# Later pick-up of the softmax guards, single weight loads, rounds of four units and an early start of the last block, in an eight-core attention and feed-forward layer

### What is the reference?

```python
# x: 8 x 2048 x 1024; 16 heads of 64
def attn(x):
    xn = (x - mean(x)) / sqrt(var(x) + 1e-5) * gamma
    q, k, v = xn @ Wq, *split(xn @ Wkv)            # to heads
    q = rotary(q) * 64 ** -0.5
    kt = einsum('bhnd,hde->bhne', rotary(k), W_bilinear)
    attn = softmax(einsum('bhid,bhjd->bhij', q, kt))
    return (attn @ v) @ Wo                         # heads joined

def ffn(x):
    x_prev = concatenate([0, x[:, :-1, :]])        # x one row earlier
    xr = mu_r * x + (1 - mu_r) * x_prev
    xk = mu_k * x + (1 - mu_k) * x_prev
    r = sigmoid(xr @ W_r.T)
    return r * (square(relu(xk @ W_k.T)) @ W_v.T)

x = layernorm(x + attn(x))
out = layernorm(x + ffn(x))
```

### What was edited?

- The job "ch" is split: "nd" sends the maxima to DRAM and back (SyncE), "ch" takes them up on VectorE and GpSimd, and is placed several jobs later in the plan. The first key guard is therefore taken up a quad later, and so on.
- Of the four weight loads that were issued together at job "ffn", one stays there; the other three are issued one by one among the first output tiles.
- A round of the loop has four units instead of two. It begins with two score pairs, then come the products and sums of the four units before, then other work for one unit, two more score pairs, and other work up to the end of the round. There are eight exponential buffers instead of four, and the block's end on VectorE is cut in two parts (`release`, `spread`).
- The token mix x_prev + mu * (x - x_prev) has one subtraction on GpSimd and two operations on VectorE per channel; before it had four on VectorE, or, in the last block, one each on ScalarE and GpSimd and two on VectorE.
- In the last block, the first four output tiles do seven of eight products before the last head pair is done, and the first four key tiles take each channel's products together as the channel arrives.
- Gaps and rates of the plan are altered a little.

```diff
-NPV = 2
+NPV = 4
+
+SPLIT = 1.0
...
-                11: [("n", "q0", g)], 13: [("ch", g)]}
+                11: [("n", "q0", g)], 13: [("nd", g)]}
 
     def row_guard(nt):
-        return {3: [("sq", "q", 2 * nt)], 4: [("n", "q", 2 * nt), ("sq", "q", 2 * nt + 1)],
-                6: [("n", "q", 2 * nt + 1)], 8: [("ch", NQD + nt - 1)]}
-
-    start += quad(0)
-    for g in range(1, NQD):
-        start += weave(quad(g), guard(g - 1))
-    first += weave([("v", tt, 1) for tt in range(NTC)], guard(NQD - 1))
+        return {2: [("sq", "q", 2 * nt)], 4: [("n", "q", 2 * nt), ("sq", "q", 2 * nt + 1)],
+                6: [("n", "q", 2 * nt + 1)], 8: [("nd", NQD + nt - 1)]}
+
+    start += quad(0) + weave(quad(1), guard(0))
+    for g in range(2, NQD):
+        extra = guard(g - 1)
+        extra[10] = [("ch", g - 2)]
+        start += weave(quad(g), extra)
+    extra = guard(NQD - 1)
+    extra[4] = [("ch", NQD - 2)]
+    extra[16] = [("ch", NQD - 1)]
+    first += weave([("v", tt, 1) for tt in range(NTC)], extra)
...
-        first += weave(items, row_guard(nt - 1) if nt > 1 else {})
+        extra = row_guard(nt - 1) if nt > 1 else {}
+        if nt > 2:
+            extra[7] = [("ch", NQD + nt - 3)]
+        first += weave(items, extra)
     first += [("gap", 3.0), ("sq", "q", 6), ("gap", 1.0), ("n", "q", 6), ("sq", "q", 7),
-              ("gap", 1.0), ("n", "q", 7), ("ffn",), ("gap", 2.0), ("ch", NQD + 2)]
+              ("gap", 1.0), ("n", "q", 7), ("ch", NQD + 1), ("nd", NQD + 2), ("ffn",)]
...
+def _segment(now):
+
+    u = int(now // NPV) * NPV
+    return u if now - u < SPLIT else u + 2
...
-                elif kind == "ch":
+                elif kind == "nd":
...
-                    for i in range(2, 6):
-                        load_wf(i)
+                    load_wf(2)
...
+                    if j == 0:
+                        if 4 * h + tt in (1, 4, 6):
+                            load_wf({1: 3, 4: 4, 6: 5}[4 * h + tt])
...
-                elif kind == "t" and job[1] == NNT - 1:
+                elif kind == "t":
                     _, j, ch = job
                     i = INDEX[job]
+                    yt = YTB[i % 2]
                     g.wait_ge(t_ev, i + 1)
-                    if ch >= 2:
+                    g.wait_ge(t_c0, i + 1)
+                    if i >= 2:
                         g.wait_ge(t_d, 2 * i - 2)
-                    g.tensor_scalar(out=TM2[ch % 2][1][:], in0=YTB[i % 2][:, 1:513],
-                                    scalar1=MURC[:, ch:ch + 1], op0=ALU.mult,
-                                    scalar2=None).then_inc(t_mp, 1)
+                    if ch < 2 and j > 0:
+                        g.wait_ge(k_sq, 8 * j)
+                    g.tensor_tensor(out=TMIX[i % 2][:], in0=yt[:, 1:513], in1=yt[:, 0:512],
+                                    op=ALU.subtract).then_inc(t_m1, 1)
...
-                    if job[1] == NNT - 1:
-                        s.mul(out=TM2[job[2] % 2][0][:], in_=bank(job),
-                              mul=MUKC[:, job[2]:job[2] + 1]).then_inc(t_ma, 1)
...
-                for w in range(u + 2, u + NPV):
-                    exponentials(w)
+                exponentials(u + 2)
+                exponentials(u + 3)
+                for job in AT_GROUP[u + 2]:
...
-                    if ch == 0 and 0 < j < NNT - 1:
-                        v.wait_ge(k_sq, 8 * j)
-                    for x, mu in enumerate((MUKC, MURC)):
-                        if j == NNT - 1:
-                            continue
-                        if i > 0:
-                            v.wait_ge(t_d, 2 * i - 1 + x)
-                        v.tensor_scalar_mul(out=TMIX[x][:], in0=yt[:, 1:513],
-                                            scalar1=mu[:, ch:ch + 1]).then_inc(t_m1, 1)
                     v.wait_ge(t_c0, i + 1)
                     v.tensor_copy(out=PRV[:, ch:ch + 1], in_=yt[:, 512:513]).then_inc(t_p0, 1)
                     if ch == 0 and j > 0:
                         v.wait_ge(k_mm, 8 * j)
                         v.wait_ge(r_mm, 8 * j)
-                    for x, (mu1, dst) in enumerate(((MUKC2, XK), (MURC2, XR))):
-                        if j < NNT - 1:
-                            v.wait_ge(t_m1, 2 * i + x + 1)
-                            mixed = TMIX[x]
-                        else:
-                            v.wait_ge(t_mp if x else t_ma, ch + 1)
-                            mixed = TM2[ch % 2][x]
+                    v.wait_ge(t_m1, i + 1)
+                    for mu, dst in ((MUKC, XK), (MURC, XR)):
                         v.scalar_tensor_tensor(
-                            out=dst[:, 512 * ch:512 * ch + 512], in0=yt[:, 0:512],
-                            scalar=mu1[:, ch:ch + 1], in1=mixed[:], op0=ALU.mult,
+                            out=dst[:, 512 * ch:512 * ch + 512], in0=TMIX[i % 2][:],
+                            scalar=mu[:, ch:ch + 1], in1=yt[:, 0:512], op0=ALU.mult,
                             op1=ALU.add).then_inc(t_d, 1)
...
+            def spread(blk):
...
+            def output_matmul(job, wf, ic):
+                lo = 2048 * ic + 512 * job[1] + 128 * job[3]
+                return t.matmul(bank(job), QT[:, lo:lo + 128],
+                                wf[:, 512 * ic:512 * ic + 512],
+                                start=(ic == 0), stop=(ic == NCH - 1))
...
-                    while now is not None and now < u + NPV:
-                        now = next(other, None)
-                    for w in range(u + 2, u + NPV):
-                        qk(w)
                 if u >= NPV:
                     for w in range(u - NPV, u):
                         pv(w)
                     for w in range(u - NPV, u):
                         sums(w)
+                if u < NU:
+                    while now is not None and now < u + SPLIT:
+                        now = next(other, None)
+                    qk(u + 2)
+                    qk(u + 3)
+                    while now is not None and now < u + NPV:
+                        now = next(other, None)
             while now is not None:
                 now = next(other, None)
+            last = NNT - 1
+
+            tiles = [("wo", last, 0, tt) for tt in range(4)]
+            t.wait_ge(f_ntt, NBLK - 1)
+            for job in tiles:
+                wait_read_of(job)
+                wf = weights_in(8 * last)
+                for ic in range(NCH - 1):
+                    output_matmul(job, wf, ic)
+            t.wait_ge(f_ntt, NBLK)
+            for job in tiles:
+                output_matmul(job, wf, NCH - 1).then_inc(o_mm, 1)
+
+            keys = [("k", last, dm) for dm in range(4)]
             for job in AFTER:
+                if job in tiles or job in keys[1:]:
+                    continue
...
                 for _ in work(job):
                     pass
```

More of the change, by code:

```diff
@@ L127, in _make_plan @@
             items += [("e", it), ("o", it)]
-        first += weave(items, row_guard(nt - 1) if nt > 1 else {})
+        extra = row_guard(nt - 1) if nt > 1 else {}
+        if nt > 2:
+            extra[7] = [("ch", NQD + nt - 3)]
+        first += weave(items, extra)
     first += [("gap", 3.0), ("sq", "q", 6), ("gap", 1.0), ("n", "q", 6), ("sq", "q", 7),
-              ("gap", 1.0), ("n", "q", 7), ("ffn",), ("gap", 2.0), ("ch", NQD + 2)]
+              ("gap", 1.0), ("n", "q", 7), ("ch", NQD + 1), ("nd", NQD + 2), ("ffn",)]
     def ffn(j, gaps):
         jobs = [("wo", j, h, tt) for h in range(2) for tt in range(4)]
-        jobs += [("gap", 3.0 * gaps), ("ln2", j), ("gap", 3.0 * gaps)]
+        jobs += [("gap", 3.0 * gaps), ("ln2", j), ("gap", 4.0 * gaps)]
+        if j == 0:
+            jobs.append(("ch", NQD + 2))
         jobs += [("t", j, ch) for ch in range(NCH)]
-        jobs += [("gap", 3.0 * gaps)]
+        jobs += [("gap", 2.0 * gaps)]
         jobs += [("k", j, dm) for dm in range(NCH)]
-        jobs += [("gap", 3.0 * gaps)]
+        jobs += [("gap", 2.0 * gaps)]
         for h in range(2):
@@ L145, in _make_plan @@
     for j in range(NNT - 1):
-        first += [("until", 128.0 * (j + 1) + 10.0)] + ffn(j, 1)
+        first += [("until", 128.0 * (j + 1) + 12.0)] + ffn(j, 1)
     rest += ffn(NNT - 1, 0)
@@ L161, in _rate @@
         return 1.0
-    return 2.75 if job[0] in ("v", "e", "o", "n") else 2.95
+    return 2.75 if job[0] in ("v", "e", "o", "n") else 3.0
 def _advance(now, job):
@@ L177 @@
     _now = _advance(_now, _job)
-    GROUP[_job] = int(_now // NPV) * NPV
+    GROUP[_job] = _segment(_now)
     for _slots in STEPS.get(_job[0], ()):
-        GROUP[_job] = int(_now // NPV) * NPV
+        GROUP[_job] = _segment(_now)
         _now += _slots / _rate(_job)
 LATE = [job for job in DURING if GROUP[job] >= NU]
-AT_GROUP = {u: [] for u in range(0, NU, NPV)}
+AT_GROUP = {u: [] for u in range(0, NU, 2)}
 for _job in DURING:
@@ L274, in build_nc @@
     XRES = [A(f"XRES{i}", [128, 512], F32, offset=196672 + 2048 * i) for i in range(4)]
```

(55 more changed lines are left out.)

### Where does the old version spend its time?

How to read it: one execution, slowest core, us unless ns; L and a number is a source line. 1 busy time by engine, 2 the same in 40 slices (tenths; PEclk the granted TensorE clock), 3 DMA queues, 4 the chain that set the end, 5 groups by cost and what they waited for, 6 DMA issues and landing times.

```text
span 1118.4 us, 20164 instructions; the slowest of 8 cores (1103.5 to 1118.4 us)
## 1 busy us (share of the span) xinstructions
PE 890.4 (80%) x6184; PEld 314.8 (28%) x6272; DVE 541.8 (48%) x1053; ACT 657.0 (59%) x705; POOL 270.7 (24%) x360
## 2 busy tenths in 40 slices
PE   4899875889896483297899978899989889995394
PEld 2543321222222120022223322333323223332242
DVE  4545353232445361156644457743555664355633
ACT  3532332577674373177778877878787777880402
POOL 6315342200232231101131123031131113022531
PEclk9788866999898696598999999899999899998697
DMA  8971100000030214610040465022445204138241
GB/s 233 282 137 28 31 2 12 11 1 3 12 71 23 50 30 80 121 57 21 1 75 7 91 152 128 6 39 39 77 110 137 57 2 76 26 82 188 45 76 76
DMA packets 24907, 75.33 MB, mean 67 GB/s; under 512 B 5352, under 2 KB 10856, under 8 KB 20072
## 3 DMA queue, kind: packets, MB, share of 16 engines
q0 software_dynamic: 9536, 48.50, 22.8%
q1 hardware_dynamic: 15272, 25.54, 7.2%
HBM read 101.55 MB, written 8.39 MB: 98 GB/s over the span
## 4 chain that ended last, share of the span: by engine, by line
PE 56%; DVE 13%; issue 10%; DMA 9%; ACT 5%; POOL 3%; SPq 3%; DVEq 1%; another core or an unknown queue 0%; ACTq 0%; POOLq 0%
PE psO L1177 9%; PE psL L1187 5%; PE psA L1154 5%; PE psF L1124 4%; PE psB L1154 4%; ACT PB L688 4%; DMA nscr<-NRM 3%; PE psG L1112 3%; SPq L440 3%; DVE BNS L718 2%; PE psB L1048 2%; PE psF L1080 2%; PE psG L1080 2%; PE psG L1048 2%; DMA NRB<-nscr 2%
## 5 line engine op out<-in xcount | busy, mean ns | idle before, releaser
L688 ACT ACTIVATE PB<-psA,CVEC 128x1024 bf16<-128x1024 f32 x256 | 286.2, 1118 | 236.2 <-PE psA L1154 232.4
L688 ACT ACTIVATE PB<-psB,CVEC 128x1024 bf16<-128x1024 f32 x256 | 284.6, 1112 | 0.0
L1177 PE MATMUL psO<-PB,VT 128*64 128x512 bf16 x1024 | 168.7, 410 | 53.6 <-DVE OST L923 52.9
L1154 PE MATMUL psB<-QT,KTT 64*128 64x512 bf16 x512 | 101.8, 392 | 20.4 <-ACT PB L688 20.3
L535 POOL TENSOR_TENSOR EO<-TROT,TROT 128x512 bf16<-128x512 f32 x64 | 80.0, 1272 | 156.8 <-DVE TROT L788 156.8
L592 POOL TENSOR_TENSOR QT<-OST,RSP 128x512 bf16<-128x512 f32 x32 | 43.2, 1351 | 268.5 <-DVE RSP L931 260.0
L1187 PE MATMUL psL<-PB,ONES 128*32 128x256 bf16 x2048 | 106.5, 286 | 0.0
L1154 PE MATMUL psA<-QT,KTT 64*128 64x512 bf16 x512 | 103.4, 400 | 3.9 <-ACT KTT L648 2.1
L1177 PEld LDWEIGHTS psO<-PB,VT 128*64 128x64 bf16 x1024 | 38.5, 110 | 154.8 <-issue 154.7
L931 DVE COPY RSP<-RCP 32x256 f32<-32x256 f32 x256 | 72.9, 285 | 10.3
L1187 PEld LDWEIGHTS psL<-PB,ONES 128*32 128x32 bf16 x2048 | 31.2, 95 | 112.3 <-issue 112.3
(11 more groups left out here) (259 smaller groups left out, 1210.4 us busy)
## 6 DMA issues: line engine op xcount, KB each, us to landing
XTL<-xres POOLq DMA_DIRECT2D x16, 512.0 KB, 15.0
WF<-wkf POOLq DMA_DIRECT2D x8, 1024.0 KB, 14.5
WF<-wr POOLq DMA_DIRECT2D x8, 1024.0 KB, 9.0
WF<-wvf POOLq DMA_DIRECT2D x8, 1024.0 KB, 8.7
XRES<-xres SPq DMA_DIRECT2D x32, 256.0 KB, 3.9
out<-Y SPq DMA_DIRECT2D x16, 512.0 KB, 2.8
WF<-wo POOLq DMA_DIRECT2D x6, 1024.0 KB, 12.1
TAB<-tab SPq DMA_DIRECT2D x4, 1024.0 KB, 20.1
```

The lines of the kernel that those rows point to most:

```text
L688: s.activation(out=PB[u % (2 * NPV)][:], in_=SBANK[u % 2][:], func=AF.Exp, scale=f32(0.125), bias=CVEC[:, blk:blk + 1]).then_inc(f_exp, 1)
L1154: ins = t.matmul(SBANK[u % 2][:, 512 * hh:512 * hh + 512], KTT[64 * hh:64 * hh + 64, 2048 * pr + 128 * kc:2048 * pr + 128 * kc + 128], QT[ ...
L1177: t.matmul(PSO[64 * hh:64 * hh + 64, :], VT[:, lo:lo + 64], PB[u % (2 * NPV)][:, 512 * hh:512 * hh + 512], start=(kc == 0), stop=(kc == NT ...
```

### How long did it take before?

| what | before |
|---|---|
| median, 3 runs | 1123.52 us |
| the profiled execution's own time | 1119.98 us |
| its span, slowest core | 1118.4 us |
| spans of the 8 cores | 1103.5 to 1118.4 us |
| PE busy (weight loads beside it) | 890.4 us, 80% (314.8 us) |
| ACT busy | 657.0 us, 59% |
| DVE busy | 541.8 us, 48% |
| POOL busy | 270.7 us, 24% |
| chain that ended last | PE 56%; DVE 13%; issue 10%; DMA 9%; ACT 5% |
| weight loads of the feed-forward part | 1024.0 KB each |

### Faster or slower?

The edit saved 7.4% of the run time.

The changed kernel took 1051.2 us, the median of 4 runs (1033.39 to 1063.24), beside 1121.44 us, the median of 4 runs of the kernel before (1118.99 to 1191.34). These medians contain executions in which one die ran at a lower clock; undisturbed runs against undisturbed runs give a ratio of 0.9265 (95% interval 0.9194 to 0.9336), and 0.9246 (0.9225 to 0.9267) in a second comparison on another chip, with 1025.91 us beside 1108.44. The forecast was 1025 us, range 990 to 1065.

The account below looks back on a forecast made before the run. It took TensorE and ScalarE, alternating in the attention loop and stopped behind VectorE's waits at maxima travelling through DRAM, as the bound: 1120 - 45 - 17 - 25 - 8 = 1025 us, range 990 to 1065.

Parts of the forecast that it names:

- The guards in the loop: Attention loop: VectorE waits 60.6 us at maxima travelling through DRAM, TensorE behind it; taking them up later saves 45 us.
- The weights one by one: Last guard in the loop: three of four 1 MB weight loads no longer stand in front; counted within the 45 us.
- The start: Start of the kernel: the same waits leave TensorE idle; three guards taken up later save 17 us.
- The rounds of four: Attention loop: one round of four for two of two saves 0.25 us, over some 100 undisturbed rounds 25 us.
- The last block: Last block: a token mix with one GpSimd subtraction a channel and output products started earlier save 8 us together.
- The feared way to the other side: Loop: ScalarE waits 0.88 us longer for scores in each of 128 rounds, adding 113 us, so 1163 us.

### Why the prediction held

The forecast was 95 us less, 1025 us; undisturbed runs show 7.35% less, 82 us of 1120, and the time of 1051.2 us lies inside the range. The direction and the main cause were right, but the sum was helped by luck: the guards, in the loop and in the start, gave about 70 us where 62 were forecast, the rounds and the last block 15 us where 33 were, and the two errors partly cancel. The terms of the sum one by one, with "blocks" for the 32 pieces of the loop (16 units each) by which the traces were cut:

- **The guards in the loop, 45 us: right.** The forecast took 45 us off the path because VectorE stands, in its program order, at maxima that travel through DRAM. It stood there for 101.2 us in six waits, three of them (60.6 us) in the loop, and TensorE stopped behind it, for 40.7 us at one bank alone. This is the main cause of the gain. With only the guards taken up later (and sent ahead of the weight loads) the kernel took 1040.75 us beside 1110.99, 6.2% less of the whole 7.4%; that wait disappeared, and blocks 1 to 7 took 189.3 us where they had taken 232.9, 43.6 us less. With only the late take-up undone in the changed kernel, 4.0% came back.
- **The weights one by one, counted in the same 45 us: a cause only in the old order.** The forecast had three of four loads kept from standing in front of the last guard. Issued one by one in the kernel before they gave 1.9%, since the small transfer of the last guard took 7.76 us and not 26.69. Once the guard is sent ahead of the loads, it makes no difference whether they come together (block 7 in 31.0 us) or singly (30.8 us).
- **The start, 17 us: mis-sized.** The forecast counted 17 us of idle TensorE behind three guards. The end of block 0 moved by 27.7 us in the pair of traces. With the guards alone, on one chip, it moved from 225.2 to 196.8 us, and of these 28.4 us 22.5 were idle time of TensorE and 5.9 were products that ran at a lower clock behind the stops. So the idle time was counted too low, and the clock was left out.
- **The rounds of four, 25 us: too large on top of the guards, and in the wrong blocks.** The forecast was 0.25 us for each of "some 100 undisturbed rounds", about as many as blocks 8 to 31 have (96). The saving per full round held (0.22 us measured, 5.42 for 5.64). The step that failed is the count: blocks 8 to 31 took 537.4 us and not 541.1, 3.7 us less. Put into a kernel that has the late guards, the rounds gave 1.4%, 15 us, as the changed kernel with rounds of two took 1041.69 us, and most of it lies in blocks 1 to 7 (176.5 and 178.5 us, 189.2 with rounds of two). The rounds alone, in the kernel before, gave 2.6%, 28 us, near the 25 forecast, but only 12.6 us of it in blocks 8 to 31, so that nearness is luck.

  In the changed kernel the full blocks 20 to 22 gained (64.3 us for 68.1) and the light blocks 15 to 19, with little other work, lost (116.9 us for 111.9). In the light ones TensorE falls to half clock, and four units of products and sums take 2.82 us and not 1.53; but with the rounds alone those blocks took 113.2 us at the same low clock, and blocks 8 to 31 together 528.5 us. So together with rounds of four some other part of the change costs about 9 us there on the slowest cores, and about 5 us by the median of the eight (536.0 and 531.3 us). With rounds of two the same parts cost nothing (540.5 us, 541.1 before). Which part it is was not separated: the plan's gaps and rates, the later start of the feed-forward jobs and the mix on GpSimd are the candidates.
- **The last block, 8 us: wrong, it gave nothing** (108.9 us behind the loop before, 110.1 after). The forecast itself said that the chain there also runs through transfers that stay (they are 11.9 and 10.1 us of it in the changed kernel), and still counted a gain. Output tiles that are ready earlier only wait longer for the store of the block ahead. The token mix, forecast as shorter, became 4.6 us longer, because GpSimd's subtraction waits for a one-column copy that VectorE does only after the two mixes of the channel before; what the key tiles won (5.2 us) pays for that.

The feared way to the other side, that ScalarE would wait 0.88 us longer in each of 128 rounds, did not come: in a full stretch of the loop ScalarE was busy for 42.8 of 50 us, 40.7 before. With the terms at what they proved to be, 70 us for the guards in loop and start (1110.99 to 1040.75 us with them alone), 15 for the rounds on top and nothing for the last block, the sum would have been 85 us.

### What carries over to other kernels?

An engine that runs in order should not take up a value that travels through DRAM where it is sent, but as late as its first reader allows, with other work in between: here this, with the last guard sent ahead of the loads, was 6.2 of 7.4 per cent, and the late take-up alone 4.0. Send small transfers ahead of large loads. Where an engine is made to stop less often, count the lower clock behind its stops too, and not their idle time alone. A gain per round counts only in rounds that its engine limits; before it is multiplied, go through the blocks and ask what sets each, and before an engine's work is started early, look whether its reader waits for something else.

### What did the runs show of the hardware that was not expected?

- A transfer of 0.3 KB on SyncE's queue took 1.5 us behind transfers of 32 KB (4.5 us at another guard). Right behind four loads of 256 KB on its own queue it took 7.76 us with one 1 MB load of GpSimd's queue issued 4.7 us earlier, and 26.69 us with four.
- A clock between TensorE's two levels. In one execution of the changed kernel the mean granted clock from 100 to 150 us was 0.81 on cores 0, 1, 6 and 7 and 1.00 on cores 2 to 5, by stretches of core 0 and of core 2:

```profile
100.00:150.00 50.00, 49.65 (x209) 18.06 (x212) 30.45 (x49) 19.23 (x36) 26.17 (x23) 0.81 0.18 33
```

```profile
100.00:150.00 50.00, 46.78 (x235) 18.62 (x233) 35.06 (x55) 20.56 (x39) 30.20 (x27) 1.00 0.16 33
```

  On core 0 eight products took 2.10 us all through this phase, where they take 1.73 us at full clock: busy all the time, it still does fewer. Its block 0 ends at 207.8 us, that of core 2 at 192.1, so the slowest core of the first chip lost some 15 us by it.
- The profiled execution of the kernel before, on the same chip, had it as well, on cores 0 to 3, 6 and 7. From 100 to 150 us, on core 6 with it and on core 4 without:

```profile
100.00:150.00 50.00, 38.87 (x159) 13.98 (x161) 23.13 (x38) 14.34 (x27) 23.28 (x22) 0.75 0.17 33
```

```profile
100.00:150.00 50.00, 36.78 (x174) 14.19 (x173) 24.35 (x40) 16.52 (x32) 22.28 (x21) 0.86 0.15 30
```

  So both sides of the first pair of spans carry it. On cores 4 and 5, which were free of it both times, the end of block 0 moved by more: from 223.0 to 189.6 us and from 224.8 to 191.6. The profiled executions on the two other chips did not show it: there block 0 of the kernels with late guards ended at 191.6 to 196.8 us on all cores. The Trainium skill, "TensorE: Matmul & The Clock Gate", Part 1, tells of a current limiter that takes a whole die to 13/16 of the clock. 0.81 is that value; but here two cores of each die had it in one execution, and all of one die and two cores of the other in another, and the measurement decides.
